# Product-key stage: the shift of the key scores accumulated by TensorE, and the scores copied to SBUF by ScalarE

### Which function is being tuned?

```python
q = jnp.einsum('bnd,de->bne', x, w_q)
mean = jnp.mean(q, axis=(0, 1))
var = jnp.var(q, axis=(0, 1))
q = (q - mean) * jax.lax.rsqrt(var + BN_EPS) * bn_gamma + bn_beta
q = q.reshape(b, n, 2, H, KD).transpose(2, 0, 1, 3, 4)
sim = jnp.einsum('pbnhd,hkpd->pbnhk', q, keys)
sx, ix = jax.lax.top_k(sim[0], TOPK)
sy, iy = jax.lax.top_k(sim[1], TOPK)
all_scores = (sx[..., :, None] + sy[..., None, :]).reshape(b, n, H, TOPK * TOPK)
...
scores, pk = jax.lax.top_k(all_scores, TOPK)
...
h = gelu_new(h)
h = jax.nn.softmax(scores, axis=-1) * h
out = jnp.einsum('bnhk,bnhkd->bnd', h, wu)
```

### What was edited?

The 512 shift values stay one row (1 x 512) in SBUF, and the product that spread them over the partitions in `fold_keys`, with its copy, is gone. Each tile's scores are now two accumulating products into the same PSUM bank: the tile with the folded weights, then a row of ones with the shift row. ScalarE copies the sum to SBUF, after the exponential of head 0 of the tile before (the first copy stands ahead of the loop), and VectorE no longer adds the shift.

```diff
-        shift, keys_scaled, shift_row = sb("shift", [P, G]), sb("keys_scaled", [P, G, 32]), sb("shift_row", [1, G * 32])
+        shift, keys_scaled = sb("shift", [P, G]), sb("keys_scaled", [P, G, 32])
...
-                pe.wait_ge(row_copied, 1)
-                nc.tensor.matmul(ps[:, 4, :], k.ones[0:1, :], shift_row[:], start=True, stop=True).then_inc(folded, 1)
                 hidden(9, PIECES)
...
-                nc.vector.tensor_copy(shift_row[:], ps[0:1, 2, :]).then_inc(row_copied, 1)
+                nc.vector.tensor_copy(shift_row[:], ps[0:1, 2, :])
                 dve.wait_ge(folded, 1)
                 nc.vector.tensor_copy(sim_weights[:], ps[:, 0, :])
-                dve.wait_ge(folded, 2)
-                nc.vector.tensor_copy(sim_shift[:], ps[:, 4, :])
...
-        sim_weights, sim_shift = sb("sim_weights", [P, 2 * H * K]), sb("sim_shift", [P, 2 * H * K])
+        sim_weights, shift_row = sb("sim_weights", [P, 2 * H * K]), sb("shift_row", [1, 2 * H * K])
...
-                    nc.tensor.matmul(SCORES, XNT[:, t * P:(t + 1) * P], sim_weights[:], start=True, stop=True).then_inc(scored, 1)
+                    nc.tensor.matmul(SCORES, XNT[:, t * P:(t + 1) * P], sim_weights[:], start=True, stop=False)
+                    nc.tensor.matmul(SCORES, k.ones[0:1, :], shift_row[:], start=False, stop=True).then_inc(scored, 1)
...
+                def copy_scores(t):
+                    act.wait_ge(scored, t + 1)
+                    if t >= 2:
+                        act.wait_ge(sums_ready, PAIRS * (t - 1))
+                    nc.scalar.copy(sim[:, t % 2].rearrange("p g k -> p (g k)"), SCORES).then_inc(sim_ready, 1)
...
+                copy_scores(0)
                 top_exponentials(0)
                 log_totals(0)
                 for t in range(T):
                     for h in range(H):
                         exponentials(t, h)
+                        if t + 1 < T and h == 0:
+                            copy_scores(t + 1)
...
-                def take_scores(t):
-                    dve.wait_ge(scored, t + 1)
-                    if t >= 2:
-                        dve.wait_ge(sums_ready, PAIRS * (t - 1))
-                    nc.vector.tensor_tensor(sim[:, t % 2].rearrange("p g k -> p (g k)"), SCORES, sim_shift[:],
-                                            ALU.add).then_inc(sim_ready, 1)
...
-                take_scores(0)
                 rank_keys(0)
...
-                    if more:
-                        take_scores(t + 1)
                     choose(t, 1)
```

More of the change, by code:

```diff
@@ L1238, in stage_l3_attention, with fold_keys @@
                       v_bias=w["rows"][:, ROWS["l3x_bv"]], o_bias=w["rows"][:, ROWS["l3x_bo"]], mask=w["l3x_mask"][:])
-def fold_keys(k, sim_weights, sim_shift, active):
+def fold_keys(k, sim_weights, shift_row, active):
     nc, ps, w, XN = k.nc, k.ps, k.w, k.XN
@@ L1255, in fold_keys @@
         var, rstd, scale = sb("var", [P, G]), sb("rstd", [P, G]), sb("scale", [P, G])
-        shift, keys_scaled, shift_row = sb("shift", [P, G]), sb("keys_scaled", [P, G, 32]), sb("shift_row", [1, G * 32])
+        shift, keys_scaled = sb("shift", [P, G]), sb("keys_scaled", [P, G, 32])
         (row_turned, mean_ready, outer_ready, cov_ready, cov_w_ready, weighted, stats_ready, var_ready, rstd_ready,
-         scaled, row_ready, row_copied, folded) = [k.sem("fold_" + n) for n in (
+         scaled, row_ready, folded) = [k.sem("fold_" + n) for n in (
             "row_turned", "mean_ready", "outer_ready", "cov_ready", "cov_w_ready", "weighted", "stats_ready",
-            "var_ready", "rstd_ready", "scaled", "row_ready", "row_copied", "folded")]
+            "var_ready", "rstd_ready", "scaled", "row_ready", "folded")]
         h_ready, h_active = k.sem("l1f_h_ready"), k.sem("l1f_h_active")
@@ L1382, in active @@
             return k.places[("early_experts", "product_keys")[b - 2]][:].rearrange("p (c n) -> p c n", c=CH)
-        fold_keys(k, sim_weights, sim_shift, active)
+        fold_keys(k, sim_weights, shift_row, active)
         sim, pair_sums = sb("sim", [P, 2, 2 * H, K]), sb("pair_sums", [P, H, TOP * TOP])
```

### What did one profiled run look like?

One profiled execution on the slowest core, in us unless ns is written; L12 is line 12 of the kernel. 1 busy time (PEld: TensorE's weight loads), 2 busy tenths in 40 slices (PEclk: granted clock), 3 DMA queues, 4 the chain that ended last, 5 costly groups with the idle time before them and its releaser, 6 DMA issues. The chain is left out here.

```text
span 1993.8 us, 39276 instructions
## 1 busy us (share of the span) xinstructions
PE 1650.8 (83%) x11095; PEld 1133.2 (57%) x11095; DVE 1307.9 (66%) x3117; ACT 1076.3 (54%) x2031; POOL 580.2 (29%) x468
## 2 busy tenths in 40 slices
PE   4769979896777769999898999899769977888749
PEld 3647745564656645775676577577645633333448
DVE  4543367626999976665664666466568788888525
ACT  4123336435555546765674776577427654777403
POOL 2000011105888862432231332223111040000034
PEclk9869979988898889999999999999969977999859
DMA  1400000000000000000000000000040000000021
GB/s 46 178 1 1 0 1 1 1 1 1 1 1 1 1 1 1 2 1 2 2 0 3 1 1 1 2 2 0 2 145 1 1 1 0 1 1 1 1 76 50
DMA packets 14018, 26.50 MB, mean 13 GB/s; under 512 B 2115, under 2 KB 10504, under 8 KB 13087
## 3 DMA queue, kind: packets, MB, share of 16 engines
q1 hardware_dynamic: 12351, 21.34, 3.0%
q0 software_dynamic: 1504, 3.16, 0.5%
HBM read 18.31 MB, written 6.64 MB: 13 GB/s over the span
## 5 line engine op out<-in xcount | busy, mean ns | idle before, releaser
L1996 DVE COPY l2x_probsT<-ps 128x384 f32<-128x384 f32 x256 | 142.6, 557 | 190.4 <-PE ps L1820 188.4
L1925 ACT ACTIVATE product_keys<-ps,l2x_neg_max 128x589 f32<-128x589 f32 x256 | 192.8, 753 | 109.4 <-DVE l2x_neg_max L1990 55.8
L1416 POOL TENSOR_TENSOR l1f_sums<-l1f_sim 128x2048 f32<-128x2048 f32 x64 | 231.1, 3643 | 67.1 <-DVE l1f_sim L1498 38.0
L1435 PE MATMUL ps<-ident,l1f_chosen 128*128 128x128 f32 x1024 | 148.0, 294 | 68.2 <-DVE l1f_chosen L1533 47.3
L1990 DVE TENSOR_REDUCE l2x_neg_max<-ps 128x1 f32<-128x589 f32 x256 | 194.3, 760 | 11.1 <-PE ps L1804 11.1
L1477 ACT ACTIVATE ps<-l1f_sums,l1f_bias 128x1024 f32<-128x1024 f32 x128 | 142.9, 1118 | 92.8 <-DVE l1f_chosen L1533 74.7
L1820 PE MATMUL ps<-ident,product_keys 128*128 128x128 f32 (+1 forms) x1280 | 182.7, 273 | 6.0 <-DVE l2x_probsT L1996 3.4
L1729 POOL TENSOR_TENSOR l2x_q_low<-early_experts,l2x_q_high 64x512 fp32r<-64x512 f32 x128 | 162.8, 1272 | 84.4 <-ACT l2x_q_high L1899 69.4
L2573 DVE TENSOR_REDUCE l3f_neg_max<-ps 128x1 f32<-128x512 f32 x256 | 159.7, 682 | 30.5 <-PE ps L2484 30.5
L1435 PEld LDWEIGHTS ps<-ident,l1f_chosen 128*128 128x128 f32 x1024 | 121.8, 150 | 99.2 <-DVE l1f_chosen L1533 71.5
L1839 PE MATMUL ps<-l2x_probsT,product_keys 128*64 128x256 f32 (+1 forms) x1280 | 165.6, 389 | 3.1 <-ACT l2x_probsT L1933 3.1
(11 more groups left out here) (443 smaller groups left out, 3381.3 us busy)
## 6 DMA issues: line engine op xcount, KB each, us to landing
l3m_places<-w_l1f_up SPq DMA_DIRECT2D x1, 2955.5 KB, 11.3
l3m_rows<-l3m_places SPq DMA_DIRECT2D x5, 514.0 KB, 6.1
early_experts<-in_l0f_w SPq DMA_DIRECT2D x2, 1024.0 KB
early_experts<-in_l3f_w SPq DMA_DIRECT2D x1, 2048.0 KB, 7.8
product_keys<-in_l3f_w SPq DMA_DIRECT2D x1, 2048.0 KB, 12.3
product_keys<-in_l1f_wq SPq DMA_DIRECT2D x1, 1024.0 KB, 6.9
product_keys<-in_l1f_wqT SPq DMA_DIRECT2D x1, 1024.0 KB, 8.8
w_l1f_downT<-in_l1f_downT SPq DMA_DIRECT2D x1, 512.0 KB, 9.6
```

The source lines that it names most:

```text
L1416: nc.gpsimd.tensor_tensor(sums[:, n % SUM_SLOTS].rearrange("p h (i j) -> p h i j", i=K), sim[:, t % 2, h:h + 2, :].unsqueeze(3).broadcast_ ...
L1435: ins = nc.tensor.matmul(TURNED[:, c * P:(c + 1) * P], chosen[:, n % CHOSEN_SLOTS, c * P:(c + 1) * P], k.ident[:], start=(h == 0 and c % 4 ...
L1925: nc.scalar.activation(probs[:, u % 2, :], S(u), ACT.Exp, bias=neg_max[:, u % 2:u % 2 + 1], accum_out=total[:, pair, i, j:j + 1]).then_inc ...
L1996: nc.vector.tensor_copy(turned_place(u)[:, 0:SPLIT, :], ps[:, 4, 0:SPLIT * P].rearrange("p (c n) -> p c n", n=P)).then_inc(dve_took, 1)
```

### How fast was the old version?

| | before |
|---|---|
| time, median of 3 runs | 1991.82 us (1990.86 to 1994.67) |
| profiled execution, its own time | 1995.55 us |
| span of the profiled execution | 1993.8 us |
| granted TensorE clock over the span | 0.921 |
| PE busy | 1650.8 us (83%) |
| DVE busy | 1307.9 us (66%) |
| ACT busy | 1076.3 us (54%) |
| POOL busy | 580.2 us (29%) |

### What happened to the run time?

The edit hardly moved the run time (+0.41%).

The changed kernel is slower: 2002.97 us (median of 5 runs, 2001.71 to 2004.45) against 1994.67 us for the kernel before in the same comparison. The ratio is 1.0041, with a 95% interval of 1.0026 to 1.0056, or 8.2 us more (0.0041 of 1994.67). The profiled execution took 2004.45 us, with a span of 2002.7 us (1993.8 before).

A forecast was written before the change was run, and what follows sets the result against it. VectorE is busiest, but its one wait per tile is for TensorE's chain, which the row product lengthens. Loop +3.6, start +0.8 and +2.7, fold -1.05 sum to +6.0 us: 1998.0 us, in 1990.5 to 2005.0.

The forecast's parts named there:

- The removal of the addition: VectorE in each tile: the addition takes 0.68 us, and without it what follows the mix is 0.60 us shorter.
- The row product: TensorE between the turns of heads 6 and 7: priced at 0.86 us by its columns, all of it delaying the mix.
- the net of 0.26 us a tile: Loop: row product less the shorter part after the mix, +0.26 us in each of 14 tiles, +3.6 us.
- The start of the loop: First tiles: first scores +0.8 us; second scores at a low clock, delaying the choice of head 1, +2.7 us.
- The fold: Ahead of the hidden products: one product fewer in the fold, -1.05 us.
- The way to the other side: TensorE's chain: the row product hides, VectorE keeps 0.60 us in 14 tiles, 8.4 us less, 1983.4 us; no chance given.

### Why was the prediction right, and which of its terms were off?

The prediction was 1998.0 us, slower by 6.0 us, on this argument: VectorE bounds the loop, but its one wait per tile, ahead of the mix, is for TensorE, and the new row product lies in exactly that chain. The kernel became slower by 8.2 us (ratio 1.0041, 1.0026 to 1.0056) and took 2002.97 us. The mechanism and the direction held. The time was 5.0 us above the forecast, of which 2.85 us is only the kernel before, which took 1994.67 us beside the changed one and 1991.82 us in the runs that the forecast started from.

**Main cause.** The product with the shift row stands on TensorE between the turns of heads 6 and 7, which VectorE's mix waits for. It makes that wait 1.57 us in place of 0.36, 1.21 us more, while the addition that left VectorE was worth 0.60 us. Net +0.60 us in a tile: 16.85 us in place of 16.25. The waits of VectorE for TensorE ahead of the mix, over 495 to 715 us (engine and line that waited, whom it waited for, us in total, times, longest), in the kernel before and the changed kernel:

```profile
DVE l1f_mixed L1542 <- PE ps L1435: 4.8, 13, 0.4
```

```profile
DVE l1f_mixed L1541 <- PE ps L1432: 20.4, 13, 1.6
```

Both halves and the place were shown apart, beside the kernel before at 1996.45 us. With the row product kept and the copy given back to VectorE a tile took 17.46 us and the kernel 2014.8 us. With ScalarE's copy kept and the row product left out it was 15.65 us and 1981.56 us. With both kept, and both products of the scores moved behind the turn of head 7 (the copy behind the exponential of head 1), it was 15.39 us and 1981.26 us, with no wait ahead of the mix. So it is neither the work of TensorE as such nor ScalarE's copy, but where the product stands. How much the kernel before would gain from moving its scores alone was not run.

**The removal of the addition**, priced at 0.60 us in a tile: right. Before the 15th mix, where no scores stand in the chain, the changed kernel gains just that: 15.20 us in place of 15.81.

**The row product**, priced at 0.86 us by its columns: too low, and this is the term that was mis-sized. With one row it cost 1.20 us (1.57 against 0.37 us of wait between the changed kernel and the one without the product), with 128 rows (the same shift with zeros below it) 0.86 us, as priced (1.23 against 0.37). So the 0.34 us above the price go with the depth of one row. With it the weight load of the row product starts together with the product (591.61) and not during the one before it, as it does when the product is 128 rows deep (582.86, for a product at 583.29). Why the load starts so late no run shows. By the net of 0.26 us a tile the loop was forecast at +3.6 us. The 13 tiles between the first and the 14th mix cost 0.60 us each, 7.8 us, and came to +7.1 us, because four tiles before, with the granted clock at 0.50 in part, were longer by 1.0 us in all, and one after by 0.3 us: there, at a granted clock of 1.00, VectorE stood idle for 0.21 us ahead of a choice (533.80) with nothing in the trace that it waited for. From this 0.6 us goes for the 15th mix: +6.5 us.

**The start of the loop**: predicted +0.8 us for the first scores and +2.7 us for the second, where ScalarE's copy holds up the exponential of head 1. The first ranking starts 2.80 us after the first scores in place of 1.86 (+0.94), and the choice of head 1 comes 10.76 us after the ranking in place of 8.01 (+2.75). Both totals came out near the forecast, the second with some luck: the row product there took 2.00 us at a granted clock of 0.50 (471.83 to 473.83), not the 1.7 that it was priced at, and the times that the forecast gave, 475.5 less 472.94, are 2.56 us and not 2.7. The rest up to the first mix adds 0.85 us, and the row product of the first tile stands in it. All of the +4.55 us up to the first mix goes with the row product: with ScalarE's copy alone the stretch took 25.82 us against 25.80 before. It went with the place too: with both products behind the turn of head 7 and the copy behind the exponential of head 1, the choice of head 1 followed that of head 0 without a wait, and the stretch took 25.29 us.

**The fold**: predicted -1.05 us for the lost product. The stretch got 2.8 us shorter. The product is 1.05 us of it. Most of the remainder is the hidden products behind it, 46 passes that took 21.05 us in place of 22.67: before, the granted clock was 0.55 from 438.2 to 442 us, and after, 1.00 from 438.6 to 442 us. The four kernels of the experiments, none of which has the product in the fold, show 27.96 us for the stretch, as the changed kernel does. The kernel before has one trace, so whether its clock falls there in every execution, and why, stays open.

**Sum.** The misses partly cancel, and that part is luck: from the first mix on the loop was forecast too cheap by 2.9 us (6.5 against 3.6), ahead of it another 0.85 us was missing, and the fold came out 1.7 us cheaper than forecast. In the traces 1.7 us more ahead of the fold and 1.1 us less behind the loop come on top, which the change doesn't explain. The way to the other side named in the prediction, that the row product hides, did not happen: TensorE's chain from the turn of head 6 to that of head 7 had no gap, and the wait grew by 1.21 us.

### What carries over to other kernels?

The busiest engine of a stage need not be what a tile waits for at every point: before work is moved off it, look for the one bracket with a wait on it and follow the engine named there back instruction by instruction. Work added to that chain cost its full time here (1.20 us of row product, 1.21 us more of wait), and the same work placed where that engine waits anyway (behind the turn of head 7, while VectorE mixes: TensorE's next turn waited 1.32 us for the mix in the changed kernel) no longer delayed the mix: 2002.97 us became 1981.26 us by moving one call and the copy that reads it (the kernel before took 1994.67 and 1996.45 us beside them). And a product's columns alone did not price it: they gave the 0.86 us of the product 128 rows deep, and were 0.34 us short for the one of one row between products of 128.

### What did the hardware show that I had not expected?

A product of one row (stationary 1 x 128, moving 1 x 512) between products of 128 rows cost 1.20 us, one of 128 rows and the same columns 0.86 us. Measured from start to start, the row product came 0.96 us after the scores (0.86 with 128 rows), and the next turn 1.05 us after it (0.86); the last 0.06 us are in the turn itself (1.13 against 1.07 us from its start to the mix). A load of one row takes as long as one of 128, to a few ns: 184 ns against 190 in the median. Forms of the two loads, in the changed kernel and with 128 rows (duration in ns: least, median, most):

```profile
L1424 PEld LDWEIGHTS ps<-l1f_shift_row,ones x32: 181/184/333, 463.0 to 709.7; 1*128 1x128 f32 x32
```

```profile
L1425 PEld LDWEIGHTS ps<-l1f_shift_row,ones x32: 190/190/337, 457.1 to 698.9; 128*128 128x128 f32 x32
```

What differs is where the loads stand. Single passes of the changed kernel:

```profile
591.09 0.59 PE L1423 MATMUL ps<-l1f_sim_weights,XNT 128*128 128x512 f32 x1
591.61 0.69 PE L1424 MATMUL ps<-l1f_shift_row,ones 1*128 1x512 f32 x1
591.71 0.18 PEld L1424 LDWEIGHTS ps<-l1f_shift_row,ones 1*128 1x128 f32 x1
592.14 0.59 PE L1424 MATMUL ps<-l1f_shift_row,ones 1*128 1x512 f32 x1
592.66 0.14 PEld L1432 LDWEIGHTS ps<-ident,l1f_chosen 128*128 128x128 f32 x1 [0.76 <-DVE l1f_chosen L1532]
```

With 128 rows all passes here are 0.43 us apart, and each load starts 0.43 us ahead of its product. With one row they are 0.52, 0.53 and 0.52 us apart, and two loads, the first of one row and the first of the turn behind it, start only with their products; the second load of one row starts 0.43 us ahead again (591.71 for 592.14). So an estimate from these rows: 0.09 us goes at each change, into one row and out of it, and about 0.10 and 0.06 us for the two loads that no product hides, together 0.34 us.

The same trace has other changes of depth, in later layers. From a product 128 rows deep to one of 32 the load starts with its product at all 62 steps from the layer-3 product that reads `l3f_values` to the one that reads `l3f_k_stack`, 60 of them again 0.52 us after the pass before; those products change in width too (128*32 to 32*128):

```profile
1722.84 0.18 PEld L2496 LDWEIGHTS ps<-l3f_q_stack,l3f_k_stack 32*128 32x128 f32 x2 [0.84 <-ACT perceiver L2546]
1722.85 0.50 PE L2496 MATMUL ps<-l3f_q_stack,l3f_k_stack 32*128 32x512 f32 x2
```

From 128 rows to 77, at the same 64 columns, the load starts 0.21 us ahead of its product at all 64 steps in layer 2 (at 850.32 here, for a product at 850.52):

```profile
850.32 0.14 PEld L1835 LDWEIGHTS ps<-l2x_probsT,product_keys 77*64 77x64 f32 x1
```

So not every change of depth holds up the load. What decides it no run shows.
